# Four gated cross-attention layers: another order on GpSimd in the first attention, fewer dummy products and earlier roundings in the two 16-head attentions

## The chip, the cores and the metric

One core of one Trainium2 chip runs the whole program. The metric is the device time of one execution in microseconds (us). TensorE does matrix products and transposes, VectorE, ScalarE and GpSimd do elementwise work, SyncE issues the transfers. The profile calls them PE (its weight loads PEld), DVE, ACT, POOL and SP.

## The reference

The state x (8 batches of 128 tokens, 128 features) goes through four layers. Each adds a gated cross-attention on a fixed context and then a gated feed-forward block:

```
x = x + tanh(g_xattn[0]) * L0_xattn(layernorm(x), ctx, mask)      # 16 heads of 8 features
x = x + tanh(g_ffn[0])   * L0_ffn(layernorm(x))                   # 16 experts, 4 used, and a shared one
x = x + tanh(g_xattn[1]) * L1_xattn(layernorm(x), ctx, ctx)
x = x + tanh(g_ffn[1])   * L1_ffn(layernorm(x))                   # weights quantised to 8 bits, plus LoRA
x = x + tanh(g_xattn[2]) * L2_xattn(ctx, layernorm(x))            # latents, 8 heads of 64
x = x + tanh(g_ffn[2])   * L2_ffn(layernorm(x))                   # 8 experts, 2 used
x = x + tanh(g_xattn[3]) * L3_xattn(layernorm(x), ctx, ctx)       # 16 heads of 8 features
x = x + tanh(g_ffn[3])   * L3_ffn(layernorm(x))                   # 64 experts, 6 used
```

The two 16-head attentions are `softmax(q k^T / sqrt(8)) v` per head and batch. The quantisation of L1_ffn is `round(w / s)` clipped to 8 bits and multiplied by `s` again, with `s = max|w| / 127` for each of two weight matrices.

## The kernel before

The eight lines above are stages 0 to 7. Features lie on the 128 partitions, tokens along the free axis, in two halves c of 512 (four batches each). There is no scheduler: each engine has its instructions in the order in which its block of the code is written, and semaphores connect them.

Stages 0 and 6 share one function `attn(inst)` per engine (inst 0 and 1). Keys and queries are laid out as rows, 4 groups ("quads") of 4 heads with 32 rows a head: an upper part, a rest and some helper rows. A value is split into its rounded part (fp32r) and the rest. The key rows of batches 0 to 3 (quads n = 0 to 3) are split on VectorE (L1937, L1938). Those of batches 4 to 7 (n = 4 to 7, the late key rows) are split on GpSimd by `late_keys` (L627 a rounding, L630 a subtraction). ScalarE makes the raw rows out of PSUM first (L1497, semaphore `a_k_raw`). The query rows of the second half are rounded on ScalarE (`q_round_out`, L1509) and finished on VectorE (`q_rows_split`, L1953).

For a batch b the attention goes: `scores(b)` on TensorE (L834), their row maxima on VectorE (`largest`, L1968, two halves), a transpose of the maxima (`turn_tops`, L853), which VectorE adds to the query rows (`take_tops`, L1974); then `turned_scores(b)` (L866: the same products turned and with the maximum taken off), exponentials on ScalarE (`exp`, L1543, two halves), products with v (`probs_v`, L886), a transpose (`turn_o`), a division on VectorE (L1983, L1987), `turn_back`, the output projection (`through_o`, L908), an update on ScalarE (L1528) and its addition to x on GpSimd (L641 in stage 0, L619 in stage 6). The code is pipelined over the batches: `turned_scores(b)` waits for `take_tops(b)`, for the exponentials of b - 1 and for the first half of the maxima of b + 1; `scores(4)` waits for all late key rows (`a_k_late`). `keep_warm(n)` issues n products of the identity with itself, whose result nobody reads (L723, each two rows of the profile).

The norm of the next stage begins with L734 for each half, as soon as the updates of its four batches are in x.

The quantisation for stage 3 is done ahead of time on GpSimd in stage 0. VectorE takes row maxima of the two matrices (L2270), GpSimd the maximum over the partitions (`partition_all_reduce`, L634, semaphore `d_max`), VectorE the scales from it (`beside0`, L2277 to L2279), and GpSimd does twenty steps of `fake_quantise` (ten for each matrix, L594 to L612; buffer `diag`). VectorE waits for all twenty (`d_step`) in stage 2, ahead of L2305. Between them GpSimd adds the updates of stage 0 to x, and then it serves the mixture of stage 1 (`moe(MOE[0])`, whose last instruction is an L562).

In the order of GpSimd's program the instruction named ISA ahead of L634 and that ahead of L627 are MODIFY_POOL_CONFIG in the trace.

Of the kernel before, what the change touches and what calls it, by code (L numbers as in the profile page):

```python
# [13 lines left out]
def flamingo_kernel(nc, a, out):  # L14
# [14 lines left out]
    with ctx:  # L29
# [130 lines left out]
        bank = [banks[:, n, :] for n in range(8)]  # L160
# [176 lines left out]
        d_up_out = signal("d_updates_out")  # L337
        d_scaled, d_step = signal("d_scaled"), signal("d_step")
        QUANTISED = 20

        def ffn_weights(n):
            return mats1[:, (5 + 4 * n) * P:(9 + 4 * n) * P]
# [66 lines left out]
        def score_bank(b, r):  # L409
            return 2 * ((b + r // 2) % 3) + r % 2  # L410
# [111 lines left out]
        def _(pool):  # L522
# [98 lines left out]
            def late_keys(inst):  # L621
                for i, n in enumerate(range(4, 8)):
                    done, rounded = 4 * inst + i, late_rounds[inst][i % 2]
                    pool.wait_ge(a_k_raw, 8 * inst + 5 + i)
                    if i >= 2:
# [4 lines left out]
                    nc.gpsimd.tensor_tensor(k_rows[:, n - 4, HALF:2 * HALF], k_raw(inst, n), rounded,  # L630
                                            ALU.subtract).then_inc(a_k_late, 1)

            pool.wait_ge(d_rowmax, 2)
            nc.gpsimd.partition_all_reduce(w_max[:, 2:4], w_max[:, 0:2], P, REDUCE_MAX).then_inc(d_max, 1)  # L634
            late_keys(0)
            for k in range(10):
                fake_quantise(k // 10, k % 10)
            for b in range(B):
                pool.wait_ge(update_ready, b + 1)
                dst = x[:, b // BH, b % BH * P:b % BH * P + P]  # L640
                nc.gpsimd.tensor_tensor(dst, dst, upd[:, b % 4 * P:b % 4 * P + P], ALU.add).then_inc(x_updated, 1)  # L641
                for k in range(10 + 2 * b, min(12 + 2 * b, QUANTISED)):
                    fake_quantise(k // 10, k % 10)
            pool.wait_ge(in_mats3, 16)
            pool.wait_ge(a_q, 8)
            spread_columns(0, mats3[:, 0:P])
            spread_columns(1, mats3[:, P:2 * P])
            moe(MOE[0])

            for c in range(2):  # L650
                pool.wait_ge(xc_mul, c + 1)
# [61 lines left out]
        def _(pe):  # L713
# [99 lines left out]
            def attn(inst):  # L813
# [110 lines left out]
                if inst == 0:  # L924
                    k0(7)
                    q_rows_of(0, 1, range(0, 1))
                    turn_tops(0)
                    scores(1)
                    q_rows_of(0, 1, range(1, 3))
                else:  # L930
                    q_rows_of(1, 1, range(2, 4))
                    pe.wait_ge(a_q_raw, 15)
                    keep_warm(4, bank[6])
                    turn_tops(0)
                    scores(1)
                    pe.wait_ge(a_q_raw, 16)
                    keep_warm(8, bank[7])
                for b in range(B):
                    turned_scores(b)
                    if b == 0 and inst == 0:  # L940
                        q_rows_of(0, 1, range(3, 4))
                    if b >= 2:
                        turn_o(b - 2)
                    if b + 1 < B:
                        turn_tops(b + 1)
                    if b < 2:
                        keep_warm(5, bank[score_bank(b + 2, 0)])
                    if b >= 4:
                        through_o(b - 4)
                    if b >= 3:  # L950
                        turn_back(b - 3)
                    if b + 2 < B:
                        scores(b + 2)
                    if b >= 1:
                        probs_v(b - 1)
                    elif inst == 0:
                        pe.wait_ge(a_q_raw, 8)
                        attn_v(0, 0, bank[7])
                        pe.wait_ge(a_taken, 2)
                        attn_v(0, 1, bank[6])  # L960
                    else:
                        keep_warm(10, bank[6])
                turn_o(B - 2)
                through_o(B - 4)
                turn_back(B - 3)
# [501 lines left out]
        def _(act):  # L1467
# [65 lines left out]
            def attn(inst, s, before):  # L1533

                tb = B * inst
                back, y = bank[6][:, 2 * P:3 * P], bank[6][:, 3 * P:4 * P]

                def exp(b, p):
                    act.wait_ge(a_st, 2 * (tb + b) + p + 1)
                    if b >= 2:  # L1540
                        act.wait_ge(a_pv, tb + b - 1)
                    at = score_bank(b, 2 * p)
                    fn(probs_of(b, p), banks[:, at:at + 2, :], ACT.Exp, scale=SCALE_A).then_inc(a_exp, 1)  # L1543

                def copy_o(b):
                    act.wait_ge(a_pv, tb + b + 1)
                    if tb + b > 0:
                        act.wait_ge(a_turned, tb + b)
                    fn(o_sb[:, 0:2, :], bank[o_bank(b)][:, 0:2 * P], ACT.Copy).then_inc(a_ocopy, 1)

                def copy_back(b):
                    act.wait_ge(a_back, tb + b + 1)
                    if tb + b > 0:
                        act.wait_ge(a_y, tb + b)
                    fn(o_fm[:, 0, :], back, ACT.Copy).then_inc(a_ofm, 1)

                def batch_update(b):
                    act.wait_ge(a_y, tb + b + 1)
                    if b + 1 < B:
                        act.wait_ge(a_back, tb + b + 2)  # L1560
                    if inst == 0:
                        update(s, y, b - 3 if b > 3 else None, P, b % 4 * P)
                    else:
                        update(s, y, before + b, P)

                def beside_first():
                    if inst == 0:
                        q_raw_out(0, 1, 3)
                    else:
                        q_round_out(1, 1, 0)  # L1570

                def beside_second():
                    q_round_out(inst, 1, 1)
                    q_round_out(inst, 1, 2)
                    if inst == 0:
                        act.wait_ge(pool_ready, 6)
                        v_token_major(0, 0, bank[7])

                for b in range(B):
                    exp(b, 0)  # L1580
                    if b == 0:
                        beside_first()
                    if b == 1 and inst == 0:
                        v_token_major(0, 1, bank[6])
                    if b >= 3:
                        copy_back(b - 3)
                    if b >= 4:
                        batch_update(b - 4)
                    exp(b, 1)
                    if b == 0:  # L1590
                        beside_second()
                    if b == 1:
                        q_round_out(inst, 1, 3)
                    if b >= 1:
                        copy_o(b - 1)
                copy_back(B - 3)
                batch_update(B - 4)
                copy_o(B - 1)
                for b in (B - 2, B - 1):
                    copy_back(b)  # L1600
                    batch_update(b - 1)
                batch_update(B - 1)
# [272 lines left out]
            q_rows_out(1)  # L1875
            for m_ in range(4):
                q_raw_out(1, 1, m_)
            act.wait_ge(tgb_ready, 4)
            attn(1, 6, 24)
            norm(NORM_OF[7][0])  # L1880
# [4 lines left out]
        def _(dve):  # L1885
# [386 lines left out]

            def beside0(b):

                if b == 0:
                    dve.wait_ge(d_max, 1)
                    link(v.tensor_scalar(w_scale, w_max[:, 2:4], 1.0 / 127.0, None, ALU.mult))  # L2277
                    link(v.reciprocal(w_inv, w_scale))
# [283 lines left out]
```

## Time and profile before

| | us |
|---|---|
| time, median of 3 runs (lowest, highest) | 569.95 (567.73, 573.09) |
| the profiled execution: its own time | 571.6 |
| the profiled execution: span from first to last instruction | 569.8 |
| busy: PE, PEld, DVE | 533.0, 389.5, 345.5 |
| busy: ACT, POOL | 358.8, 302.5 |

Rows of a timeline give the start in us, the duration in us, the engine, the line, the operation, output and inputs, and how many instructions were merged (xN); in brackets stands how long the engine was idle before it and what ended that. The mean granted clock of TensorE over the span was 0.967 of full speed.

### The profile page before, as it was taken

What the parts mean: (1) busy time and instruction counts of PE and PEld (TensorE: products, weight loads), DVE (VectorE), ACT (ScalarE), POOL (GpSimd) and SP (SyncE); (2) the same over time, 40 slices, a digit from 0 to 9 for tenths busy, and PEclk for the clock granted to TensorE, in tenths of its full rate; (3) what the DMA queues carried; (4) which work ended last, traced back from release to release, by engine and by line L of the source; (5) the groups of instructions that cost most, each with busy time, mean ns of one, the idle gap of its engine ahead of it and who ended that gap; (6) DMA issues with size and microseconds to landing.
All of it is one profiled execution on the core that took longest, in us unless ns stands there. A gap on an engine that the chain in (4) does not pass through costs nothing.

```text
span 569.8 us, 10046 instructions
## 1 busy us (share of the span) xinstructions
PE 533.0 (94%) x3527; PEld 389.5 (68%) x3527; DVE 345.5 (61%) x658; ACT 358.8 (63%) x703; POOL 302.5 (53%) x287
## 2 busy tenths in 40 slices
PE   8997988999999998999889998998899999999997
PEld 5465766786555776777555554576687888888885
DVE  3786538566642655443584667688177666666665
ACT  3673567665766448889665565666675566666663
POOL 7059984682031105656124688300134888888884
PEclk8895599999999999999999999999989999999999
DMA  8300001241000000000000101000011666666641
GB/s 267 145 3 2 1 3 44 82 102 56 0 1 0 2 1 1 1 3 1 1 2 1 43 14 51 19 2 2 2 46 28 196 171 184 169 189 170 186 125 37
DMA packets 14850, 33.53 MB, mean 59 GB/s; under 512 B 2913, under 2 KB 8433, under 8 KB 14673
## 3 DMA queue, kind: packets, MB, share of 16 engines
q1 hardware_dynamic: 14800, 32.89, 20.0%
q8 instruction: 29, 0.48, 0.3%
q14 instruction: 21, 0.16, 0.1%
HBM read 32.03 MB, written 0.85 MB: 58 GB/s over the span
## 4 chain that ended last, share of the span: by engine, by line
PE 72%; DVE 10%; ACT 6%; issue 5%; POOL 5%; DMA 1%; SPq 0%; ACTq 0%; DVEq 0%; POOLq 0%
PE bank L1022 9%; PE bank L1023 9%; PE bank L1024 9%; PE bank L1279 3%; PE bank L1305 3%; PE bank L777 2%; PE bank L886 2%; PE bank L740 2%; PE bank L1290 2%; PE bank L1416 2%; PE bank L734 2%; PE bank L1314 2%; PE bank L866 2%; PE bank L834 2%; PE bank L723 2%
## 5 line engine op out<-in xcount | busy, mean ns | idle before, releaser
L562 POOL TENSOR_TENSOR h_lo<-wc,h_hi 128x512 fp32r<-128x512 f32 x54 | 70.2, 1302 | 14.7 <-ACT h_hi L1684 14.1
L1022 PE MATMUL bank<-xn_hi,w_hi 128*128 128x512 f32 x168 | 65.8, 392 | 2.3 <-DVE xn_lo L2207 1.5
L1024 PE MATMUL bank<-xn_hi,w_lo 128*128 128x512 f32 x168 | 65.5, 390 | 0.0
L1023 PE MATMUL bank<-xn_lo,w_hi 128*128 128x512 f32 x168 | 65.5, 390 | 0.0
L2196 DVE TENSOR_TENSOR wb<-arena,bank 128x512 f32<-128x512 f32 x64 | 44.0, 688 | 34.3 <-PE bank L1024 34.2
L1684 ACT ACTIVATE h_hi<-wc 128x512 fp32r<-128x512 f32 x54 | 34.1, 634 | 38.7 <-DVE wc L2204 28.1
L554 POOL TENSOR_TENSOR w_lo<-ring,w_hi 128x384 fp32r<-128x384 f32 x42 | 42.6, 1017 | 16.4 <-ACT w_hi L1661 16.4
L562 POOL TENSOR_TENSOR h_lo<-arena,h_hi 128x512 fp32r<-128x512 f32 x26 | 33.6, 1294 | 21.2 <-ACT h_hi L1684 21.2
L1968 DVE TENSOR_REDUCE top_wide<-bank 128x8 f32<-128x1024 f32 x32 | 37.7, 1220 | 6.8 <-PE bank L834 6.8
L1022 PEld LDWEIGHTS bank<-xn_hi,w_hi 128*128 128x128 f32 x168 | 31.5, 188 | 10.1 <-issue 1.9
L1677 ACT ACTIVATE bank<-bank 128x512 f32<-128x512 f32 x64 | 37.2, 581 | 1.6 <-PE bank L1024 1.6
L1024 PEld LDWEIGHTS bank<-xn_hi,w_lo 128*128 128x128 f32 x168 | 31.5, 188 | 6.6
L1023 PEld LDWEIGHTS bank<-xn_lo,w_hi 128*128 128x128 f32 x168 | 31.5, 188 | 6.5
L686 POOL TENSOR_TENSOR xs_lo<-wa,xs_hi 128x512 fp32r<-128x512 f32 x16 | 21.5, 1343 | 25.7 <-ACT xs_hi L1826 25.7
L1022 PE MATMUL bank<-h_hi,w_hi 128*128 128x512 f32 x80 | 31.6, 395 | 1.3 <-POOL h_lo L562 1.3
L663 POOL TENSOR_TENSOR wb<-wa,sum 128x512 f32<-128x512 f32 x16 | 16.6, 1041 | 28.8 <-DVE sum L2033 28.8
L2204 DVE TENSOR_TENSOR wc<-wb,bank 128x512 f32<-128x512 f32 x42 | 28.9, 689 | 4.6 <-ACT bank L1677 0.9
L1024 PE MATMUL bank<-h_hi,w_lo 128*128 128x512 f32 x80 | 31.2, 390 | 0.0
L1023 PE MATMUL bank<-h_lo,w_hi 128*128 128x512 f32 x80 | 31.2, 390 | 0.0
L619 POOL TENSOR_TENSOR x<-x,upd 128x128 f32 x8 | 3.7, 457 | 47.4 <-ACT upd L1528 47.4
L1684 ACT ACTIVATE h_hi<-arena 128x512 fp32r<-128x512 f32 x26 | 16.5, 635 | 17.5 <-DVE arena L2204 13.7
L663 POOL TENSOR_TENSOR sq<-cen,sum 128x512 f32<-128x512 f32 x16 | 16.7, 1041 | 16.3 <-DVE sum L2033 16.3
(374 smaller groups left out, 1406.0 us busy)
## 6 DMA issues: line engine op xcount, KB each, us to landing
arena<-comb_rows SPq DMA_DIRECT2D x64, 256.0 KB, 4.0
ring<-in_experts SPq DMA_DIRECT2D x42, 192.0 KB, 2.5
ring<-in_experts SPq DMA_DIRECT2D x8, 256.0 KB, 3.2
mats<-in_mats SPq DMA_DIRECT2D x1, 1472.0 KB, 9.8
mats<-in_mats SPq DMA_DIRECT2D x1, 832.0 KB, 5.9
mats<-in_mats SPq DMA_DIRECT2D x2, 320.0 KB, 7.8
x<-in_x_t SPq DMA_DIRECT2D x1, 512.0 KB, 3.8
context<-in_ctx_t SPq DMA_DIRECT2D x1, 512.0 KB, 4.7
```

Of the source, the lines that this page charges most:

```text
L554: nc.gpsimd.tensor_tensor(w_lo[:, slot, 0:384], ring[:, slot, 0:384], w_hi[:, slot, 0:384].bitcast(f32), ALU.subtract).then_inc(m_w_lo, 1)
L562: nc.gpsimd.tensor_tensor(h_lo[:, v % 3, :], hidden_of(v), h_hi[:, v % 3, :].bitcast(f32), ALU.subtract).then_inc(m_h_lo, 1)
L663: nc.gpsimd.tensor_tensor(by_head(normed_of(u)), by_head(exp_of(u)), sum2[:, u, :].unsqueeze(2).to_broadcast([P, 2, 256]), ALU.mult).then_ ...
L686: nc.gpsimd.tensor_tensor(xs_lo[:, k % 4, :], wa[:, k % 2, :], xs_hi[:, k % 4, :].bitcast(f32), ALU.subtract).then_inc(e_xl, 1)
L1022: mm(out, w, x_, start=start, stop=False)
L1023: mm(out, w, x_rest, start=False, stop=False)
L1024: return mm(out, w_rest, x_, start=False, stop=stop)
L1677: fn(bank[g][:, :] if v >= FAR else wa[:, v % 2, :], bank[g][:, :], ACT.Silu).then_inc(m_silu, 1)
L1684: fn(h_hi[:, v % 3, :], hidden_of(v), ACT.Copy).then_inc(m_h_hi, 1)
L1968: v.tensor_reduce(tops, banks[:, at:at + 2, :].rearrange("p r (m k) -> p r m k", m=QUADS), X, ALU.max)\
L2196: v.tensor_tensor(wb[:, c, :], pair_w[:, slot, c * HALF:c * HALF + HALF], bank[up][:, :], ALU.mult)\
L2204: v.tensor_tensor(hidden_of(unit), wb[:, unit % 2, :], bank[g][:, :], ALU.mult).then_inc(m_h, 1)
```

## The change

Four things change, all in stages 0 and 6 and in GpSimd's program up to the end of stage 1:

- GpSimd does the late key rows of stage 0 ahead of the maximum over the partitions. On VectorE the scales move with it, from behind the maxima of batch 0 to the end of turn b = 1 of the loop.
- Six quantisation steps stand ahead of the loop over the updates (were ten), eight between the updates (were ten), and the last six behind the mixture of stage 1.
- In stage 0 the ten dummy products of turns 0 and 1 become one, and the product of the last query quad stands behind `turn_tops(1)`. In stage 6 the dummies of the first turns, 4, 8, 5, 10 and 5, become none, 4, 2, 4 and 1.
- In stage 6 ScalarE rounds all four query quads of the second half ahead of the first exponential (two were between and two behind the exponentials of batch 0, the last behind those of batch 1).

```diff
+        BESIDE_FIRST = 14
...
+            late_keys(0)
             pool.wait_ge(d_rowmax, 2)
             nc.gpsimd.partition_all_reduce(w_max[:, 2:4], w_max[:, 0:2], P, REDUCE_MAX).then_inc(d_max, 1)
-            late_keys(0)
-            for k in range(10):
+            for k in range(6):
                 fake_quantise(k // 10, k % 10)
             for b in range(B):
...
-                for k in range(10 + 2 * b, min(12 + 2 * b, QUANTISED)):
+                for k in range(6 + 2 * b, min(8 + 2 * b, BESIDE_FIRST)):
                     fake_quantise(k // 10, k % 10)
...
             moe(MOE[0])
+            for k in range(BESIDE_FIRST, QUANTISED):
+                fake_quantise(k // 10, k % 10)
...
                     q_rows_of(1, 1, range(2, 4))
-                    pe.wait_ge(a_q_raw, 15)
-                    keep_warm(4, bank[6])
                     turn_tops(0)
                     scores(1)
                     pe.wait_ge(a_q_raw, 16)
-                    keep_warm(8, bank[7])
+                    keep_warm(4, bank[7])
                 for b in range(B):
                     turned_scores(b)
-                    if b == 0 and inst == 0:
-                        q_rows_of(0, 1, range(3, 4))
                     if b >= 2:
                         turn_o(b - 2)
                     if b + 1 < B:
                         turn_tops(b + 1)
-                    if b < 2:
-                        keep_warm(5, bank[score_bank(b + 2, 0)])
+                    if b == 0 and inst == 0:
+                        q_rows_of(0, 1, range(3, 4))
+                    if b == 1 or b == 0 and inst == 1:
+                        keep_warm(1 if b else 2, bank[score_bank(b + 2, 0)])
...
-                        keep_warm(10, bank[6])
+                        keep_warm(4, bank[6])
...
-                if b == 0:
+                if b == 1:
                     dve.wait_ge(d_max, 1)
```

On ScalarE the calls of `q_round_out(1, 1, ...)` leave `beside_first`, `beside_second` and the turn b = 1, and stand behind the four `q_raw_out(1, 1, m_)`.

GpSimd, stage 0, before: from the last memset to the first quantisation steps.

```order
L545 MEMSET v_ones 128x64x2x8 [waits pool_ready]
L634 ISA
L634 ISA w_max<-w_max 128x2 [waits d_rowmax]
L627 ISA
L627 TENSOR_SCALAR arena<-arena,rest_cols 128x512 [waits a_k_raw]
L630 TENSOR_TENSOR k_rows<-arena 128x512 [waits a_k_round]
...
L594 TENSOR_SCALAR diag<-mats,w_stat 128x512 [waits d_scaled]
L596 TENSOR_SCALAR diag<-diag,w_stat 128x512 [waits d_step]
```

The same place now (line numbers are one or two higher):

```order
L546 MEMSET v_ones 128x64x2x8 [waits pool_ready]
L628 ISA
L628 TENSOR_SCALAR arena<-arena,rest_cols 128x512 [waits a_k_raw]
L631 TENSOR_TENSOR k_rows<-arena 128x512 [waits a_k_round]
...
L631 TENSOR_TENSOR k_rows<-arena 128x512 [waits a_k_round]
L636 ISA
L636 ISA w_max<-w_max 128x2 [waits d_rowmax]
L595 ISA
L595 TENSOR_SCALAR diag<-mats,w_stat 128x512 [waits d_scaled]
```

There are three changes of GpSimd's configuration instead of two, and two of them now stand between the late key rows and the first quantisation step, around the maximum.

VectorE, stage 0, before: from the maxima of batch 0 on.

```order
L1968 TENSOR_REDUCE top_wide<-bank 128x2x4 [waits a_scores] x2
L2277 TENSOR_SCALAR w_stat<-w_max 128x2 [waits d_max]
L2278 RECIPROCAL w_stat<-w_stat 128x2 [waits dve_chain]
L2279 TENSOR_SCALAR w_stat<-w_stat 128x2 [waits dve_chain]
L1974 TENSOR_TENSOR q_rows<-bank,q_rows 128x4x128 [waits a_top_turned]
```

VectorE now: from the maxima of batch 3 to those of batch 4.

```order
L1969 TENSOR_REDUCE top_wide<-bank 128x2x4 [waits a_top_turned,a_scores] x2
L1954 SCALAR_TENSOR_TENSOR q_rows<-arena,rest_cols 128x512 [waits a_q_round]
L2278 TENSOR_SCALAR w_stat<-w_max 128x2 [waits d_max]
L2279 RECIPROCAL w_stat<-w_stat 128x2 [waits dve_chain]
L2280 TENSOR_SCALAR w_stat<-w_stat 128x2 [waits dve_chain]
L1975 TENSOR_TENSOR q_rows<-bank,q_rows 128x4x128 [waits a_top_turned]
L1984 RECIPROCAL o_inv<-bank 128x16 [waits a_turned]
L1988 TENSOR_TENSOR o_tok<-bank,o_inv 128x128 [waits a_inverse]
L1969 TENSOR_REDUCE top_wide<-bank 128x2x4 [waits a_top_turned,a_scores] x2
```

The wait for `d_max` now stands ahead of the addition of batch 3's maxima (L1975), the division of batch 0 and the maxima of batch 4.

## Rows read from the trace of the kernel before

**Rows 1.** The page's 40 equal slices of the span, TensorE's granted clock in tenths.

```profile
PEclk8895599999999999999999999999989999999999
```

**Rows 2.** The chain of waits that ended last, 25 to 92 us: start, length, what.

```profile
30.19 4.64 issue
...
47.80 1.12 PE bank L834 x13
```

**Rows 3.** Timeline of GpSimd, stages 0 and 1.

```profile
27.69 0.38 POOL L634 PARTITION_ALL_REDUCE w_max<-w_max  x1 [15.45 <-DVE w_max L2270]
34.82 1.57 POOL L627 TENSOR_SCALAR arena<-arena,rest_cols 128x512 fp32r<-128x512 f32 x1 [6.75 <-issue]
...
41.02 2.00 POOL L627 TENSOR_SCALAR arena<-arena,rest_cols 128x512 fp32r<-128x512 f32 x1
...
47.67 1.56 POOL L594 TENSOR_SCALAR diag<-mats,w_stat 128x512 f32<-128x512 f32 x1
...
57.40 0.62 POOL L606 TENSOR_SCALAR diag<-diag 128x512 f32<-128x512 f32 x1
...
62.48 0.46 POOL L641 TENSOR_TENSOR x<-x,upd 128x128 f32<-128x128 f32 x1
...
132.34 1.30 POOL L562 TENSOR_TENSOR h_lo<-wc,h_hi 128x512 fp32r<-128x512 f32 x1 [0.74 <-ACT h_hi L1684]
```

**Rows 4.** Timeline of TensorE, stage 0: scores of batch 4, turned scores of batch 3, next norm.

```profile
47.80 1.12 PE L834 MATMUL bank<-k_rows,q_rows 32*128 32x128 f32 x16 [3.56 <-POOL k_rows L630]
...
50.71 1.12 PE L866 MATMUL bank<-q_rows,k_rows 32*128 32x128 f32 x16
...
82.60 0.30 PEld L734 LDWEIGHTS bank<-x,centre 128*128 128x128 f32 x2 [0.60 <-POOL x L641]
```

**Rows 5.** Short windows: length, busy time of PE, PEld, DVE, ACT, POOL; granted clock; DMA.

```profile
45.00:45.50 0.50, 0.00 (x0) 0.00 (x0) 0.50 (x2) 0.50 (x1) 0.50 (x1) 0.71 0.00 0
...
69.00:69.50 0.50, 0.32 (x2) 0.01 (x1) 0.50 (x2) 0.15 (x2) 0.50 (x1) 0.90 0.00 0
...
214.00:216.00 2.00, 0.36 (x4) 0.00 (x0) 1.46 (x4) 1.78 (x8) 0.47 (x1) 1.00 0.00 0
```

**Rows 6.** Timelines of ScalarE and VectorE, stage 0, and VectorE in stage 2.

```profile
25.15 0.67 ACT L1497 ACTIVATE arena<-bank,bias_rows 128x512 f32<-128x512 f32 x1
...
30.40 0.16 DVE L2277 TENSOR_SCALAR w_stat<-w_max 128x2 f32<-128x2 f32 x1
...
44.84 0.68 DVE L1974 TENSOR_TENSOR q_rows<-bank,q_rows 128x512 fp32r<-128x512 f32 x1
...
45.72 0.29 DVE L1987 TENSOR_TENSOR o_tok<-bank,o_inv 128x128 f32<-128x128 f32 x1
...
151.18 1.28 DVE L2305 SCALAR_TENSOR_TENSOR mats<-wd,mats 128x512 f32<-128x512 f32 x2
```

**Rows 7.** Instructions of line 634: durations in ns, first and last start in us.

```profile
L634 POOLq MODIFY_POOL_CONFIG  x2: 7/7/7, 12.4 to 12.5; - x2
```

**Rows 8.** Timelines of ScalarE, VectorE and TensorE, stage 6.

```profile
368.64 0.69 ACT L1504 ACTIVATE arena<-bank,bias_rows 128x512 f32<-128x512 f32 x1 [0.17 <-PE bank L797]
...
370.44 2.35 DVE L1968 TENSOR_REDUCE top_wide<-bank 128x8 f32<-128x1024 f32 x2
...
372.30 0.67 PE L866 MATMUL bank<-q_rows,k_rows 32*128 32x128 f32 x16
...
373.06 1.03 ACT L1543 ACTIVATE wb<-bank 128x1024 f32<-128x1024 f32 x1 [3.73 <-PE bank L866]
...
374.73 0.75 DVE L1953 SCALAR_TENSOR_TENSOR q_rows<-arena,rest_cols 128x512 fp32r<-128x512 f32 x1 [1.94 <-ACT arena L1509]
...
376.00 2.35 DVE L1968 TENSOR_REDUCE top_wide<-bank 128x8 f32<-128x1024 f32 x2
...
385.86 0.67 PE L866 MATMUL bank<-q_rows,k_rows 32*128 32x128 f32 x16 [0.47 <-DVE top_wide L1968]
...
412.58 0.30 PEld L734 LDWEIGHTS bank<-x,centre 128*128 128x128 f32 x2 [0.80 <-POOL x L619]
```

More of the change, by code:

```diff
@@ L1568, in beside_first @@
                         q_raw_out(0, 1, 3)
-                    else:
-                        q_round_out(1, 1, 0)
                 def beside_second():
-                    q_round_out(inst, 1, 1)
-                    q_round_out(inst, 1, 2)
                     if inst == 0:
+                        q_round_out(0, 1, 1)
+                        q_round_out(0, 1, 2)
                         act.wait_ge(pool_ready, 6)
@@ L1591, in attn @@
                         beside_second()
-                    if b == 1:
-                        q_round_out(inst, 1, 3)
+                    if b == 1 and inst == 0:
+                        q_round_out(0, 1, 3)
                     if b >= 1:
@@ L1877, in _ @@
                 q_raw_out(1, 1, m_)
+            for m_ in range(4):
+                q_round_out(1, 1, m_)
             act.wait_ge(tgb_ready, 4)
```

## Prediction

> **What bounds the kernel now.** I read the chain of waits first. Nearly everything on it is TensorE, but around 30 us it shows 4.64 us of "issue", then GpSimd's late key rows, then TensorE's scores of batch 4 at 47.80 [rows 2]. TensorE's timeline puts 3.56 us of idle time ahead of that, ended by GpSimd's last late key row [rows 4]. GpSimd's own timeline says why the keys were late: it waited 15.45 us for VectorE's row maxima, did the maximum over the partitions (27.69 to 28.07), then did nothing for 6.75 us with no releaser named, and began the first key at 34.82 although that key's raw row had been ready at 25.82 [rows 3, 6]. The 6.75 us stand behind a change of configuration; the other change, at 12.4, lies inside the 15.45 us, so whether it cost anything can't be seen [rows 3, 7].
>
> The idle time costs twice. In the window from 45.0 the granted clock is 0.71 with PE and PEld both at 0.00; it is 0.90 only in the window from 69.0, and slices four and five of the page stand at 5 [rows 1, 5]. Idle time doesn't always do this: 214 to 216 us holds 1.64 us without products at clock 1.00 [rows 5]. What a low clock costs follows from the two attentions, which are the same work: from the turned scores of batch 3 to the next norm it takes 82.60 − 50.71 = 31.89 us in stage 0, where most of it ran at 1.2 GHz, and 412.58 − 385.86 = 26.72 in stage 6 [rows 4, 8]: 5.2 us.
>
> In stage 6 GpSimd isn't late. There VectorE idles 1.94 us, until 374.73, for ScalarE's rounding of a query quad, and the maxima of batch 2 start at 376.00 behind it [rows 8].
>
> **Part 1, keys ahead of the maximum.** The keys can start at about 25.9 [rows 6]. Before, four took 47.67 − 34.82 = 12.85, and the roundings spread from 1.57 to 2.00; with the last three at 1.57, 11.55 [rows 3]. I take 12.4, nearer the upper end since VectorE and ScalarE work beside them as before: done at 38.3 (37.5 to 38.8). Scores of batch 4 then don't wait for them; TensorE could start them at 47.80 − 3.56 = 44.24 [rows 4], some 0.2 sooner with fewer dummies.
>
> The maximum now follows the keys and takes both configuration changes into the open. The change towards it has no price in the trace: its nearest rows are 6.75 for the change back, and 15.45, the idle time that hid it, as the upper end; the lower end is nothing [rows 3]. I take 6.75, the same kind of operation: the maximum ends at 38.3 + 6.75 + 0.38 = 45.4 (38.7 to 54.1).
>
> The Trainium skill ("GPSIMD Engine Reference", "2.1 Instruction dispatch") says that the first call to freshly loaded GpSimd code pays a load of some 6 us, measured there as 5.95, which no instruction shows. That speaks against this order; by 5.95 the maximum would end 0.8 sooner and the total be 0.8 lower.
>
> VectorE meets `d_max` sooner than the 44.84 of batch 3's addition, since the three scale instructions left 30.40 (some 0.16 each, 0.5 with their gaps) [rows 6]: about 44. It stalls until 45.4, and the stall holds the addition of batch 3's maxima, the division of batch 0 and the maxima of batch 4, and through them turned scores(3). From `d_max`: 0.5 for the scales, 45.72 + 0.29 − 44.84 = 1.17 for addition and division [rows 6], and half of 2.35 for the first half of the maxima [rows 8], 2.85 in all. Turned scores(3) come at 48.3 instead of 50.71 [rows 4]: −2.4. TensorE, with scores(4) and the products of batch 2 done by about 46, idles some 2.5 us there. That is between the idle time that lost the clock (3.56) and one that didn't (1.64), nearer the first; I take it that the clock falls again, some 3 us later than before, and that the products run at 2.4 GHz until then give back some 0.4. Stage 0: **−2.8** (−1 to −4). The wait isn't removed: 3.56 of it become 2.5 in another place.
>
> **Part 2, quantisation.** GpSimd then pays the change back, 6.75, and starts quantising at 52.1 instead of 47.67. Six steps took 57.40 − 47.67 = 9.73 before [rows 3]: 61.9, where the first update, 62.48 before, can follow at once. The last four steps of a matrix took 62.48 − 57.40 = 5.08 and the first four by that 9.73 some 6.5, so the eight steps between the updates cost 11.6, and eight updates 0.46 each: done at 77.2. TensorE wants the last update at 82.60 − 2.8 = 79.8, so 2.6 us cover this; without that cover GpSimd's end would be the norm's start. Cost 0. The last six steps stand behind the mixture, whose last instruction ends at 133.64 [rows 3], 2.8 sooner now. By 9.73, as for the first six, they end at 140.6; VectorE wants them at 151.18 − 2.8 = 148.4 [rows 6]. 8 us of cover: cost 0. What else was queued on GpSimd is the next attention's, later than that.
>
> **Part 3, stage 6.** The raw rows end at 369.33 [rows 8]. Four roundings at some 0.7 each, as the raw copies, end at 372.1, ahead of the first exponential (373.06 before). So the last two query quads no longer hold VectorE. The first exponential waits for turned scores(0), which stood at 372.30 behind sixteen records of dummies; without these they wait for the first half of batch 1's maxima, 370.44 + 1.18 = 371.6 [rows 8], so the first exponential stays between 372.1 and 373.2. Scores(2) follow at 373.3 to 374.0 and the maxima of batch 2 start near 374.0 instead of 376.00. The bounds are 0 (another wait takes over at once) and 2.5 (its 1.94 and the dummies' 0.6). I take **−2.0**; behind it VectorE and ScalarE set the pace as before.
>
> **The sum** against the profiled execution's 571.6: −2.8 − 2.0 = −4.8, 566.8; taken off the median of 569.95 it is **565.1**. The difference of 1.7 between the two lies within what the three runs spread (567.73 to 573.09).
>
> **Rivals.**
>
> - *The clock holds in stage 0.* The stall comes out shorter than 2.5 us, nearer the 1.64 that cost nothing. Then GpSimd's updates bind: done at 77.2, against the 82.60 that followed them before [rows 4], −5.4, with stage 6 −7.4: 562.6. For it: the idle time shrinks. Against: the low clock needed only one gap.
> - *The wait moves whole.* The change to the maximum costs 2.4 us more than the change back; `d_max` comes at 47.8, turned scores(3) at 50.7. Only stage 6 is left: 568.0. For it: 15.45 us could hide 9.2.
> - *Slower: the clock falls in stage 6.* There the dummies fall from 32 products to 11 between 368.5 and 378. If TensorE's gaps take the clock to 1.2 GHz there, that attention pays what stage 0 pays, 5.2, and up to 2.0 more for its first three batches, while stage 0 still gains 2.8: from 569.95 − 4.8 + 5.2 = 570.3 to 572.3. It decides once the gaps there come near 2.5 us without dummies. For it: two thirds of the dummies go. Against: scores and products of the projection stand between, and the one gap of TensorE in the rows of this attention is 0.47 [rows 8].
> - *Slower: the maximum needs nearly the 15.45.* `d_max` at 54.1, turned scores(3) at 57.0, +6.3 − 2.0: 574.2. For it: nothing bounds that change lower. Against: the change back is 6.75.
>
> **How the numbers follow.** The likeliest, 565.1, gets 0.55, with a range of its own of 562.5 to 567.5; the holding clock 0.18; the moved wait 0.12; the clock in stage 6 0.10; the long load 0.05. The range goes from 561.0 (holding clock, stage 6 at its bound, keys at their lower bound) to 572.3 (the clock in stage 6), and leaves out the long load and the tails. About 1% is what a measurement of this kernel can tell from no change: under 564.25 or over 575.6. Faster: the holding clock and some four tenths of the likeliest, 0.40. Slower: most of the long load and a clock lost in both stages, 0.06. Within: 0.54.
>
> **What would show it.** Right: the first late key (L628) near 26 on GpSimd, the maximum (L636) near 45 behind some 6.7 us of idle time, VectorE's L2278 behind a stall of 1 to 2 us, scores(4) (L837) near 44 with no wait for GpSimd, turned scores(3) (L869) near 48.3 behind 2.5 us, a clock that falls around 48 and not at 45; the quantisation's tail from about 131 to 139 with no wait at L2306; no wait of 1.94 ahead of the query quads in stage 6. Wrong: a maximum later than 47.8, updates of x that TensorE waits for, or 5s in the clock's row around 370 to 390.

## The result and the profile after

Four runs of the changed kernel take 561.60 to 565.11 us, median 563.38; the kernel before then stands at 568.88. The ratio is 0.9889, 95% interval 0.9851 to 0.9928. Six more runs beside the experiments (`changed_again`) have a median of 561.48 and a ratio of 0.9870 (0.9842 to 0.9899). So the change is worth 1.1 to 1.3%, 6.3 to 7.4 us by the ratios, which are of means (the medians differ by 5.5 and 7.7); forecast were 4.8. The profiled execution takes 562.73 us with a span of 560.9.

The span is 8.9 us shorter than that of the profile before. Where these went is read from the starts of the same instructions in both (and in the second profile of the changed kernel):

| stretch, us | before | changed | changed again |
|---|---|---|---|
| start to the first maxima on VectorE | 28.13 | 25.62 | 26.11 |
| to turned scores(3) | 22.58 | 19.08 | 19.24 |
| to the second half of the next norm | 31.89 | 29.65 | 29.53 |
| to scores(0) of stage 6 | 283.42 | 284.30 | 283.43 |
| to the second half of stage 7's norm | 46.56 | 46.14 | 45.14 |
| to the end | 157.20 | 156.15 | 156.14 |

The first line is not the change's: nothing that was edited stands ahead of those maxima on TensorE, VectorE or ScalarE. Before, TensorE's granted clock was 0.50 in the window from 12 to 14 us; in the changed kernel's it was 1.00. The change's own lines are the second and third, stage 0, with −5.7 us, and stage 6, with −0.4 and −1.4.

The page's row of TensorE's granted clock, in the 40 slices of the changed kernel; one 6 stands where before had 5 and 5:

```profile
PEclk9996999999999999999899999989999999999999
```

GpSimd's timeline of the changed kernel, to be held against [rows 3]:

```profile
23.41 1.89 POOL L628 TENSOR_SCALAR arena<-arena,rest_cols 128x512 fp32r<-128x512 f32 x1 [12.34 <-ACT arena L1498]
...
34.53 1.27 POOL L631 TENSOR_TENSOR k_rows<-arena 128x512 fp32r<-128x512 f32 x1
...
41.36 0.37 POOL L636 PARTITION_ALL_REDUCE w_max<-w_max  x1 [5.56 <-issue]
...
48.58 1.57 POOL L595 TENSOR_SCALAR diag<-mats,w_stat 128x512 f32<-128x512 f32 x1 [6.84 <-issue]
...
71.54 0.87 POOL L642 TENSOR_TENSOR x<-x,upd 128x128 f32<-128x128 f32 x2
72.75 0.46 POOL L642 TENSOR_TENSOR x<-x,upd 128x128 f32<-128x128 f32 x1 [0.34 <-ACT upd L1529]
73.85 0.45 POOL L642 TENSOR_TENSOR x<-x,upd 128x128 f32<-128x128 f32 x1 [0.65 <-ACT upd L1529]
...
132.46 1.26 POOL L613 TENSOR_TENSOR mats<-mats,diag 128x512 f32<-128x512 f32 x1
```

The keys begin as soon as ScalarE's first raw row is there and are done at 35.80. The maximum then stands behind 5.56 us of idle time with no releaser, the first quantisation step behind another 6.84. "x2" at 71.54 are two updates back to back: they had been waiting in GpSimd's queue. The last two updates then wait for ScalarE, so GpSimd has caught up by the end.

VectorE's timeline at the new wait, and in stage 2 ([rows 6]):

```profile
41.77 0.17 DVE L2278 TENSOR_SCALAR w_stat<-w_max 128x2 f32<-128x2 f32 x1 [0.56 <-POOL w_max L636]
...
42.25 0.68 DVE L1975 TENSOR_TENSOR q_rows<-bank,q_rows 128x512 fp32r<-128x512 f32 x1
...
142.91 1.29 DVE L2306 SCALAR_TENSOR_TENSOR mats<-wd,mats 128x512 f32<-128x512 f32 x2
```

TensorE's timeline there ([rows 4]): scores(4) wait for exponentials, no longer for GpSimd, and the idle time has moved ahead of turned scores(3), which wait for the first maxima of batch 4.

```profile
41.43 0.67 PE L837 MATMUL bank<-k_rows,q_rows 32*128 32x128 f32 x16 [0.50 <-ACT wb L1544]
...
44.70 0.67 PE L869 MATMUL bank<-q_rows,k_rows 32*128 32x128 f32 x16 [1.59 <-DVE top_wide L1969]
```

Windows of the changed kernel around it (length; busy us of PE, PEld, DVE, ACT, POOL; the granted clock stands behind POOL): the clock falls behind those 1.59 us and is back within the window from 54, where before it took until 69 ([rows 5]).

```profile
42.00:46.00 4.00, 2.41 (x56) 1.78 (x52) 3.62 (x7) 1.19 (x3) 0.00 (x0) 1.00 0.00 0
46.00:50.00 4.00, 3.61 (x62) 2.86 (x60) 3.42 (x5) 1.88 (x4) 1.42 (x1) 0.57 0.02 6
50.00:54.00 4.00, 4.00 (x54) 3.37 (x54) 2.06 (x5) 2.57 (x5) 3.73 (x4) 0.50 0.00 0
54.00:58.00 4.00, 3.89 (x58) 3.01 (x50) 2.58 (x5) 2.15 (x5) 3.82 (x3) 0.65 0.02 4
```

Stage 6 of the changed kernel ([rows 8]): four roundings in one row on ScalarE, done at 364.41 ahead of the first exponential; the maxima of batch 2 come 8.07 us behind scores(0) (358.65), where before it was 9.98.

```profile
361.86 2.55 ACT L1510 ACTIVATE arena<-arena,rest_sign 128x512 fp32r<-128x512 f32 x4
...
364.10 0.67 PE L869 MATMUL bank<-q_rows,k_rows 32*128 32x128 f32 x16 [0.32 <-DVE top_wide L1969]
...
366.72 2.36 DVE L1969 TENSOR_REDUCE top_wide<-bank 128x8 f32<-128x1024 f32 x2 [0.38 <-PE bank L837]
```

But the clock falls there too, twice: the windows show it, and the stage takes only 0.42 us less than before.

```profile
372.00:374.00 2.00, 2.00 (x27) 1.47 (x19) 1.93 (x3) 0.95 (x2) 0.00 (x0) 0.50 0.01 4
...
392.00:394.00 2.00, 2.00 (x33) 1.50 (x26) 0.00 (x0) 0.47 (x2) 0.00 (x0) 0.50 0.00 0
```

### The profile page after: what moved, and what is told of

Read it like the earlier page. It is cut to its first block, busy times and chain, and to the rows that moved or that the text cites. A ratio compares the mean times of both kernels' runs of the same rounds, so it can differ in the third digit from the quotient of the medians.

```text
span 560.9 us, 9928 instructions
## 1 busy us (share of the span) xinstructions
PE 521.1 (93%) x3467; PEld 379.1 (68%) x3467; DVE 343.7 (61%) x658; ACT 358.2 (64%) x703; POOL 302.7 (54%) x287
## 4 chain that ended last, share of the span: by engine, by line
PE 71%; DVE 11%; ACT 7%; issue 6%; POOL 4%; DVEq 0%; ACTq 0%; POOLq 0%
PE bank L1023 9%; PE bank L1025 9%; PE bank L1024 9%; PE bank L1280 3%; PE bank L1306 3%; PE bank L743 3%; PE bank L889 2%; PE bank L1417 2%; PE bank L1291 2%; PE bank L737 2%; DVE top_wide L1969 2%; PE bank L869 2%; PE bank L1315 2%; PE bank L1248 1%; POOL h_lo L563 1%
## 5 line engine op out<-in xcount | busy, mean ns | idle before, releaser
L666 POOL TENSOR_TENSOR sq<-cen,sum 128x512 f32<-128x512 f32 x16 | 16.7, 1041 | 16.3 <-DVE sum L2034 16.3
```

Of the source, the lines that this page charges most:

```text
L666: nc.gpsimd.tensor_tensor(by_head(normed_of(u)), by_head(exp_of(u)), sum2[:, u, :].unsqueeze(2).to_broadcast([P, 2, 256]), ALU.mult).then_ ...
```

## The experiments

The theory after the result: stage 0 gains by the order on GpSimd, and its new wait still costs a fall of the clock; stage 6 gains by the early roundings and loses by the missing dummies. Rivals: stage 0 gains by its dummies or by chance of the clock; stage 6 gives everything, or nothing. All ratios are to the kernel before, whose 64 runs beside the experiments have a median of 569.2.

**Each stage alone.** In `stage0_only` the changed kernel has stage 6 as before, with its dummies (4, 8, 5, 10 and 5) and the roundings between the exponentials:

```diff
-                    keep_warm(4, bank[7])
+                    keep_warm(8, bank[7])
...
-            for m_ in range(4):
-                q_round_out(1, 1, m_)
```

> The changed kernel with stage 6 as it was before (its 32 dummy products, roundings between the exponentials). If the two stages gain separately, as the prediction has it, the profile keeps stage 0 of the changed kernel (late keys from about 23.5 to 36, turned scores of batch 3 some 19 us behind the first maxima) and stage 6 takes the 46.6 us of before from scores(0) to the next norm. In time: 0.4 us above the changed kernel if the two short falls of the clock in its stage 6 belong to the fewer dummies (46.1 there), 1.9 above if they were chance. Rival, stage 6 gave most of the gain: 3 us or more above, near the kernel before.

565.04, ratio 0.9934 (0.9905 to 0.9964). Its stage 0 has the changed kernel's steps (turned scores(3) 19.03 us behind the first maxima). Its stage 6 takes 47.39, 0.8 more than before, with one fall of the clock (386 to 389.5): the 32 dummies with the late roundings, which held the clock in the profile before, did not hold it here. `stage6_only` is the counterpart: the kernel before with the same edits of stage 6 made.

> The kernel before with the edits of stage 6 alone. Separate gains: stage 0 as before, with 3 to 4 us of TensorE idle ahead of scores(4); in stage 6 the maxima of batch 2 some 8.1 us behind scores(0) instead of 10.0, and 0.4 to 1.9 us under the kernel before, the less the more often the clock falls in stage 6. Rival, fewer dummies cost more than the roundings give: slower than before by 1 to 5 us, with the clock at 1.2 GHz over most of stage 6.

567.02, ratio 0.9976 (0.9949 to 1.0004). The maxima of batch 2 come 8.08 us behind scores(0), as expected, yet the stage takes 47.40: the clock fell from 370.5 to 384.5. Most of the gain is therefore stage 0's. Its stage 0, unchanged, teaches more. TensorE:

```profile
45.19 1.12 PE L834 MATMUL bank<-k_rows,q_rows 32*128 32x128 f32 x16 [3.55 <-POOL k_rows L630]
```

The windows behind it:

```profile
46.00:50.00 4.00, 4.00 (x60) 3.11 (x56) 2.36 (x2) 1.12 (x2) 3.73 (x4) 0.53 0.00 0
50.00:54.00 4.00, 3.24 (x71) 2.56 (x70) 3.54 (x6) 2.56 (x5) 3.82 (x3) 1.00 0.03 6
```

And the weight loads of the next norm, second half:

```profile
78.17 0.30 PEld L734 LDWEIGHTS bank<-x,centre 128*128 128x128 f32 x2 [3.42 <-POOL x L641]
```

The same gap of 3.55 us as before, but here the clock is back at 50. Then GpSimd's twenty steps are what is late: three updates stand in a row at its end, and TensorE waits 3.42 us for the last. So the stage takes 52.65 us from the first maxima instead of 54.47. The low clock had hidden a second limit.

**The order alone.** `maximum_first` puts only the maximum back ahead of the keys:

```diff
-            late_keys(0)
             pool.wait_ge(d_rowmax, 2)
             nc.gpsimd.partition_all_reduce(w_max[:, 2:4], w_max[:, 0:2], P, REDUCE_MAX).then_inc(d_max, 1)
+            late_keys(0)
```

> The changed kernel with the maximum ahead of the late keys again on GpSimd, everything else as changed. If the order is what stage 0 gains from, the first late key starts 7 us behind the maximum, scores(4) some 19.7 us behind the first maxima, turned scores of batch 3 some 22.6 behind them (19.1 changed): 3.5 us above the changed kernel, and up to 3 more if the clock stays low longer, 567 to 570. Rival, the gain of stage 0 came from dummies and clock: 563 to 565.

565.37, ratio 0.9917 (0.9880 to 0.9955). Turned scores(3) stand 22.64 us behind the first maxima, before 22.58, and the next norm 51.24 instead of 48.73. The first late key on GpSimd:

```profile
33.53 1.57 POOL L628 TENSOR_SCALAR arena<-arena,rest_cols 128x512 fp32r<-128x512 f32 x1 [7.63 <-issue]
```

and scores(4) on TensorE:

```profile
45.69 1.12 PE L837 MATMUL bank<-k_rows,q_rows 32*128 32x128 f32 x16 [4.41 <-POOL k_rows L631]
```

The order gives 3.5 us at turned scores(3) and 2.5 at the norm; with the dummies gone but the old order, turned scores(3) stand where they stood before. The time lies between the 567 to 570 expected and the rival's 563 to 565: by the ratios (0.9917 against 0.9889 and 0.9870) the order is worth 1.6 to 2.7 us, and the intervals overlap. What shows the order is the starts, in one profile of each.

**The moved quantisation.** `quantise_as_before`:

```diff
-            for k in range(6):
+            for k in range(10):
...
-                for k in range(6 + 2 * b, min(8 + 2 * b, BESIDE_FIRST)):
+                for k in range(10 + 2 * b, min(12 + 2 * b, QUANTISED)):
...
-            for k in range(BESIDE_FIRST, QUANTISED):
-                fake_quantise(k // 10, k % 10)
```

> The changed kernel with ten quantisation steps ahead of the updates and ten between them, none behind the mixture, as before. If only the moved steps pay for GpSimd's later start, the first update waits until about 63.5 and the last until about 83.5, and the norm of stage 1 comes some 9 us later than in the changed kernel: about 572. Rival, the updates were not at GpSimd's mercy: under 565.

575.39, ratio 1.0084 (1.0047 to 1.0120): slower than the kernel before. The next norm's weight loads wait for GpSimd in both halves:

```profile
79.45 0.30 PEld L735 LDWEIGHTS bank<-x,centre 128*128 128x128 f32 x2 [1.39 <-POOL x L642]
86.28 0.50 PEld L735 LDWEIGHTS bank<-x,centre 128*128 128x128 f32 x2 [6.53 <-POOL x L642]
```

That is 7.4 us more from the first maxima to the norm (56.11 against 48.73; some 9 were expected). The ratios put the whole cost at 11 to 12 us. Behind the wait of 6.53 us the clock was low again (0.50 from 82 to 95.5 us), and the stretch from the norm to stage 6 is 2.1 us longer than the changed kernel's. Without the moved steps the new order loses.

**What the idle time on GpSimd is.** `no_maximum` copies each partition's row maxima instead (each partition is quantised by its own scale, the maximum over them is left out):

```diff
-            nc.gpsimd.partition_all_reduce(w_max[:, 2:4], w_max[:, 0:2], P, REDUCE_MAX).then_inc(d_max, 1)
+            nc.gpsimd.tensor_copy(w_max[:, 2:4], w_max[:, 0:2]).then_inc(d_max, 1)
```

> The changed kernel with a copy of the row maxima in place of the maximum over the partitions: the computation loses that maximum, each partition is quantised by its own scale, and both changes of GpSimd's configuration around it go. If the 5.56 and 6.84 us of idle time around the maximum are the two changes, the first quantisation step follows the late keys within 1 us, some 12 us sooner, VectorE has no wait for the scales, turned scores(3) come 18.2 us behind the first maxima and the updates of x don't wait for GpSimd: about 560. Rival, the idle time is GpSimd's for another reason, such as a wait for the row maxima: it stays.

558.94, ratio 0.9798 (0.9755 to 0.9840); the four runs spread from 556.52 to 564.40, and the profile is of the slowest. GpSimd:

```profile
37.22 0.18 POOL L636 COPY w_max<-w_max 128x2 f32<-128x2 f32 x1
43.28 1.56 POOL L595 TENSOR_SCALAR diag<-mats,w_stat 128x512 f32<-128x512 f32 x1 [5.88 <-DVE w_stat L2280]
```

The copy follows the last key at once: the 5.56 us go with the maximum. The step behind it did not come within the 1 us expected, as it now waits for the scales, which VectorE reaches in its own order at 42.62; it starts as soon as they are there. In the changed kernel the scales were ready at 42.34 and GpSimd stood still for 6.2 us more. So the 6.84 us are no wait for the scales, and go with the maximum too. This run takes the maximum and the two configuration changes away together: that the changes alone make the idle time is read from their place, right ahead of each stretch of it (35.8 and 41.7 us), and isn't shown apart. In ten profiles with the changed order the idle time ahead of the maximum was 5.53 to 6.00 us, that behind it 6.7 to 7.4. The Trainium skill ("GPSIMD Engine Reference", "2.1 Instruction dispatch") states 5.95 us for the first call to freshly loaded code, with no instruction that shows it. The first of the two (5.53 to 6.00) agrees with it, the second is longer.

**The wait for the maximum.** `scales_one_turn_later`:

```diff
-                if b == 1:
+                if b == 2:
                     dve.wait_ge(d_max, 1)
```

> The changed kernel with VectorE's wait for the maximum and the three scales one turn later, behind the maxima of batch 4. If that wait is what holds turned scores(3), its 0.56 us and the scales' 0.5 go from in front of batch 3's addition: turned scores(3) some 0.9 us sooner, 18.2 us behind the first maxima, TensorE's idle time there 0.7 instead of 1.59, and quantisation still begins 6.8 us behind the maximum. 0.9 us below the changed kernel; if the shorter gap also keeps the clock at 2.4 GHz, up to 2.9 more. Rival, the wait only moves on to batch 4's addition or to the updates of x: no change.

565.94, ratio 0.9929 (0.9897 to 0.9961): not the gain expected but, by the ratios, 2.3 to 3.4 us above the changed kernel. The profile has the gain in stage 0. TensorE:

```profile
44.20 0.67 PE L869 MATMUL bank<-q_rows,k_rows 32*128 32x128 f32 x16 [0.47 <-DVE top_wide L1969]
```

Windows:

```profile
46.00:50.00 4.00, 3.39 (x70) 2.58 (x71) 3.54 (x6) 2.53 (x5) 0.45 (x1) 1.00 0.03 6
50.00:54.00 4.00, 3.50 (x74) 2.65 (x74) 3.54 (x6) 3.01 (x7) 3.82 (x3) 1.00 0.00 0
```

GpSimd at the end of the stage:

```profile
72.46 1.69 POOL L642 TENSOR_TENSOR x<-x,upd 128x128 f32<-128x128 f32 x4
```

The gap shrinks from 1.59 to 0.47 and the clock holds at 2.4 GHz. The first half of the next norm comes at 70.86, 44.6 us behind the first maxima (47.8 changed), but the second must wait for GpSimd until 74.20. And in stage 6, which this edit doesn't touch, the profile loses 3.7 us: 49.85, with the clock low from 375.5 to 396. Whether that is chance or follows from the edit, no run shows.

**The dummies.** `stage6_old_dummies` has the 32 products of before and the early roundings:

```diff
+                    pe.wait_ge(a_q_raw, 15)
+                    keep_warm(4, bank[6])
...
-                    keep_warm(4, bank[7])
+                    keep_warm(8, bank[7])
...
-                        keep_warm(1 if b else 2, bank[score_bank(b + 2, 0)])
+                        keep_warm(5 if inst else 1, bank[score_bank(b + 2, 0)])
...
-                        keep_warm(4, bank[6])
+                        keep_warm(10, bank[6])
```

> The changed kernel with the 32 dummy products of stage 6 back, roundings still ahead of the exponentials. If fewer dummies let the clock fall near 371 us, the fall is gone, the maxima of batch 2 start 8.1 to 8.7 us behind scores(0), and the stage takes about 45 us to the next norm: 0.5 to 1.0 us below the changed kernel. Rival, the falls were chance or come from the moved roundings: they show here too, and the dummies ahead of turned scores(0) cost 0.6: 0.3 to 0.6 above.

562.67, ratio 0.9896 (0.9868 to 0.9925), six runs within 1.4 us of each other. `stage6_no_dummies` takes the other end, on the version with later scales below; the 5 and 5 go as well:

```diff
-                    keep_warm(4, bank[6])
-                    keep_warm(8, bank[7])
...
-                        keep_warm(10, bank[6])
```

> The version with later scales and old dummies, with no dummy product in the first turns of stage 6 at all. If dummies there hold the clock, it falls in stage 6 as in the kernels with 11 of them or more: falls of 3.4 to 20 us in all between 365 and 400, and a stage of 47 to 50 us: 2 to 4 us above that version, 563 to 565. Rival, dummies only delay: turned scores(0) 0.8 us sooner and the time 0.5 us below.

564.51, ratio 0.9906 (0.9871 to 0.9942), 3.8 us above its base. One window over stage 6, scores(0) to the second half of the norm, in the two kernels, 32 dummies first:

```profile
358.46:404.49 46.03, 40.21 (x656) 31.79 (x656) 30.50 (x44) 27.95 (x47) 3.65 (x8) 1.00 0.01 2
```

```profile
355.67:406.18 50.51, 42.00 (x592) 32.31 (x593) 30.68 (x44) 28.06 (x47) 3.65 (x8) 0.73 0.01 2
```

All three profiles with 32 dummies and early roundings take 46.03 or 46.04 us there at clock 1.00. All eight with 11 dummies show falls, at differing places: 45.01, 45.13 and 45.14 us at clock 0.96, 46.14 at 0.93, 47.40 and 47.67 at 0.86, 48.20 at 0.82, 49.85 at 0.79. Fewer dummies save 1.0 us when the clock nearly holds and lose up to 3.8 when it doesn't; their mean, 46.8, is above 46.03. With the late roundings 32 dummies held the clock in one profile of two (`before`, `stage0_only`); whether the early roundings help to hold it isn't shown.

`stage0_old_dummies` gives stage 0 its ten back:

```diff
-                    if b == 1 or b == 0 and inst == 1:
-                        keep_warm(1 if b else 2, bank[score_bank(b + 2, 0)])
+                    if b < 2:
+                        keep_warm(5 if inst == 0 else 1 if b else 2, bank[score_bank(b + 2, 0)])
```

> The changed kernel with the ten dummy products of stage 0 back. Scores(4) no longer wait for keys but for exponentials, so the dummies of batches 0 and 1 push scores by up to 0.5 us: turned scores(3) 19.1 to 19.6 us behind the first maxima, the same stall for the maximum behind it, 0 to 0.5 above the changed kernel. Rival, the dummies carry the clock over the stall: no fall near 47 us, 2 to 3 us below.

562.52, ratio 0.9853 (0.9796 to 0.9910), which can't be told from the changed kernel. Turned scores(3) stand 19.75 us behind the first maxima, a little past the range, the gap is 1.30 and the clock falls all the same (45.5 to 56): ten dummies don't carry it over. The query quad's product, moved behind `turn_tops(1)`, was not tried alone.

**The changed kernel again**, unedited.

> The changed kernel itself once more, unedited, for more times and a second profile beside the versions of it. If falls of the clock are chance around the same gaps, its profile shows the same instructions and gaps (maximum 5.6 us behind the late keys, turned scores(3) 19.1 us behind the first maxima) and other lengths of the falls, and its times spread from 561 to 568 with a median near 564. Rival, the falls belong to places in the program: falls at the same three places, 46, 370 and 391 us, and times within 1 us of 563.

561.48 (561.22 to 563.70). Neither theory of the clock holds alone. In stage 0 the fall comes at the same place again (47 to 58, behind a gap of 1.76); in stage 6 it is elsewhere, once, from 378.5 to 382.

The length of a gap doesn't settle it either. In stage 4 each of the fourteen profiles has the same gap of 2.27 us on TensorE. Behind it the clock held in twelve and fell in two (`stage6_only`, `maximum_first`). The kernel before, then `stage6_only`, with the 4 us from the end of the gap:

```profile
216.63 0.66 PE L1290 MATMUL bank<-ident,wb 128*128 128x128 f32 x4 [2.27 <-POOL wb L663]
...
216.63:220.63 4.00, 4.00 (x32) 2.91 (x34) 1.94 (x7) 3.61 (x13) 2.98 (x3) 1.00 0.00 0
```

```profile
212.01 0.66 PE L1288 MATMUL bank<-ident,wb 128*128 128x128 f32 x4 [2.27 <-POOL wb L663]
...
212.01:216.01 4.00, 4.00 (x22) 3.10 (x24) 1.83 (x5) 3.13 (x11) 2.98 (x3) 0.70 0.00 0
```

In stage 6 the clock fell without such gaps: in the 7 us ahead of the first falls of `stage6_only` (370.6) and of the two profiles of the changed kernel (370.8, 378.5) the longest gap is 0.37 to 0.64 us. What decides on a fall stays open.

**A better version.** `later_scales_old_dummies` puts together what helped, the 32 dummies of stage 6 among it, and takes two more steps from between the updates:

```diff
-        BESIDE_FIRST = 14
+        BESIDE_FIRST = 12
...
-                if b == 1:
+                if b == 2:
```

> The changed kernel with the scales one turn later, the 32 dummies of stage 6 back and eight quantisation steps behind the mixture instead of six. If the three findings are separate (the wait for the maximum makes the fall of the clock in stage 0, GpSimd's quantisation then holds the last four updates, fewer dummies make the falls in stage 6), the clock stays at 2.4 GHz in both attentions, the updates of x no longer stand four in a row behind GpSimd, the norm of stage 1 comes some 46 us behind the first maxima (48.7 in the changed kernel) and stage 6 takes 46: about 560. Rival, the clock in both stages is chance: 562 to 564, with falls in either stage.

560.75, ratio 0.9842 (0.9792 to 0.9891). Second half of the norm 45.56 us behind the first maxima, stage 6 46.03 at clock 1.00, as expected. But the clock fell in stage 0 from 68.2 to 71.6, and four updates still stand in a row, at 68.51. `fewer_steps_between` therefore sets BESIDE_FIRST to 10:

> The version with later scales and old dummies, with four quantisation steps between the updates and ten behind the mixture. If GpSimd's four updates in a row are what is late there before the norm of stage 1, it comes 0.5 to 0.9 us sooner, without the fall of the clock near 70 us; the tail ends near 139 on GpSimd, about when VectorE wants it: 0 to 1 us below that version, near 560. Rival, VectorE waits for the tail in stage 2: 1 us above it.

559.72, ratio 0.9838 (0.9796 to 0.9879). Three updates in a row, but at 65.23, and the later ones wait for ScalarE:

```profile
65.23 1.27 POOL L642 TENSOR_TENSOR x<-x,upd 128x128 f32<-128x128 f32 x3
67.70 0.45 POOL L642 TENSOR_TENSOR x<-x,upd 128x128 f32<-128x128 f32 x1 [1.19 <-ACT upd L1531]
```

The norm doesn't come sooner for it: 45.58, again with a fall from 68 to 72. The tail ends at 137.65 and VectorE reads at 140.52, so it costs nothing either. The two versions can't be told apart. Both medians are 0.1 to 0.7% under the changed kernel's two, but the intervals of the ratios overlap: that they beat it is likely, not shown.

## Why the prediction was right or wrong

The direction, the range and the mechanism of stage 0 held; 565.1 was forecast and 563.38 measured, just under the 564.25 below which the prediction calls it faster (0.40). The gain of 4.8 was too small: stage 0's term was mis-sized in two parts, and stage 6's gain, as large as forecast where it arises, did not reach the end of the stage. The two misses have opposite signs, and that the total came this near is partly luck.

- **Keys first.** 12.4 us for four keys, forecast and measured (23.41 to 35.80). Their start at 23.4 instead of 25.9 is the earlier start of the whole profile. Scores(4) no longer wait for GpSimd: right.
- **The change towards the maximum**, taken at 6.75, took 5.56. The figure of the Trainium skill ("GPSIMD Engine Reference", "2.1 Instruction dispatch"), 5.95, was nearer. So `d_max` came 16.1 us behind the first maxima instead of 17.3, VectorE's stall was 0.56 instead of 1.4, TensorE's idle time 1.59 instead of 2.5, and turned scores(3) gained 3.5 instead of 2.4. This is the first mis-sized part of "Stage 0: −2.8". `maximum_first` shows the 3.5, `no_maximum` that the idle time goes with the maximum.
- **The clock in stage 0.** It fell again, as forecast: 21.0 us behind the first maxima where before it was 17.1, so 3.9 later (some 3 were forecast). The sum gave 0.4 for that and otherwise let it run low as long as before; in both profiles of the changed kernel it was back by 58, and the stretch to the norm took 2.2 to 2.4 us less. This is the second part: −5.7 measured against −2.8. How long a fall lasts is no property of the change: the untouched stage 0 of `stage6_only` was back at 50. So how much of the 2.3 the change earns stays open; by the stage of `stage6_only` (52.65) it earned 3.9 in stage 0 in all, by that of the profile before 5.7.
- **The rival "the clock holds in stage 0"** leaned on 1.64 us without products that had cost nothing elsewhere. The gap came out at 1.59 and the clock fell. The 1.64 is what a window of 2 us holds of the gap in stage 4; the gap itself is 2.27 us, and the clock does fall behind it in two profiles of fourteen. In the stretch at turned scores(3) gaps of 1.30 to 1.76 us lost the clock in all six profiles that had them, 0.94 lost it briefly (`no_maximum`), 0.46 to 0.47 didn't there (four profiles, in which it fell later, from 68 to 72).
- **Quantisation, "cost 0" with 2.6 us of cover.** It held in both profiles of the changed kernel: the last update on GpSimd waited 0.65 and 0.64 us for ScalarE, and TensorE waited 0.60 us for it ahead of the norm, as before. But the cover was thin: two updates in a row at 71.54, three in the second profile. In `stage0_only`, with the same stage 0, four came in a row and TensorE waited 1.34 us for the last. With the clock held (`scales_one_turn_later`) GpSimd bound, as that rival said it would. The tail behind the mixture ended at 133.72 instead of 140.6, VectorE read at 142.91 instead of 148.4: the 8 us of cover forecast were 9.2. The sum shows no price for leaving the steps where they were; under the new order that is 7.4 us.
- **Stage 6, −2.0.** The maxima of batch 2 gained 1.91, as forecast, but the term took them to reach the end. Part of this was given back, with the clock low for 6.8 us of the stage in the first profile and 3.4 in the second: −0.42 and −1.42. This is the rival "the clock falls in stage 6", which had 0.10 and was taken as all or nothing; it happens in each profile with 11 dummies, in part: they take up to 4.8 us more than the best of them. The roundings alone (`stage6_old_dummies`) give 0.5.
- **The moved wait and the long load** did not happen.

Stage 0's own miss of 2.9 and stage 6's of 0.6 to 1.6 the other way make 1.3 to 2.3 us; between forecast and the first measurement lie 1.7. The profiles' stretches and the medians need not agree to the tenth, as the start alone differs by 2.5 us between the two profiles.

## What to carry to other kernels

Moving a slow step behind the work that waits moves its load along: look for who meets the new wait first, and put that reader behind it in its own queue, one turn later if it can afford it. Count dummy products as a price for a steady clock, and try them one stage at a time over several profiles, since a single one may show the best or the worst. When a fall of the clock ends, look which engine was hidden by it: here GpSimd's queue was next.

## What the runs showed of the hardware

Around a maximum over the partitions, where GpSimd's configuration changes, GpSimd stood still for 5.5 to 6.0 us ahead of it (ten profiles) and 6.7 to 7.6 behind it (thirteen) when this stood behind work; the same change inside a wait of 12.1 to 16.3 us for another engine shows no cost. TensorE's clock fell behind gaps as short as 0.94 us in an attention of small products, behind one gap of 2.27 us in only two profiles of fourteen, and in stage 6 with no gap over 0.64 us just ahead. It also falls in some executions between 10 and 21 us, before anything that was edited on TensorE: the first maxima come at 25.5 to 26.3 us without such a fall or with a brief one, and at 27.1 to 30.2 with a longer.
